# Attention scores: one wait and one signal per head instead of per pair of heads

## The chip, the cores and the metric

The kernel runs on one core of one Trainium2 chip. The metric is the device time of one execution in microseconds (us), from the first to the last instruction of the core; lower is better. Where a time of several runs is given, it is their median.

## The reference

The program is a network of two layers on x of 16 sequences, 512 tokens and 128 channels. Three of its eight parts are attention with 16 heads of 8 channels. They differ in what is added to the scores: the first adds a relative position bias and a causal mask, the second nothing, the third a causal mask alone.

```
# 1: L0_attn_a
scores = einsum('bhqd,bhkd->bhqk', q, k) / sqrt(8)
scores = scores + rel_bias
scores = where(causal, scores, -inf)
out = einsum('bhqk,bhkd->bhqd', softmax(scores), v)
# 2: L1_attn_a: no bias, no mask (k and v come from a latent of 32 channels)
# 3: L1_attn_b: q and k are rotated by position, causal mask, no bias
```

Between and behind them lie a gated recurrent block (twice), a state space scan, and a mixture of 8 experts of which each token uses 2 (twice). Layer norms stand ahead of each.

## The kernel before

All matrix products run on TensorE (PE), whose 128 rows can be used as two halves: a product over at most 64 rows uses rows 0 to 63 or rows 64 to 127. Each engine has its own instruction list, and the lists meet only in semaphores. The program is a list of phases written one behind the other; the function `attend` is one of them and runs three times. Here they are called stage A (with bias, causal), stage B (neither) and stage C (causal, no bias).

`attend` computes every score twice. One copy, S (tile `s_ps`, written by `scores_s`, L1310 to L1321), has the queries on the partitions; VectorE (DVE) takes the maximum of each of its rows (`maxima`, L1646 to L1663). The other copy, T (tile `t_ps`, written by `scores_t`, L1337 to L1371), has the keys on the partitions and already contains the subtracted maximum as two more rows of its product; ScalarE (ACT) takes its exponential (L1576) into `probs`, and `pv` (L1373) multiplies that by the values into `o_ps`.

The work is cut thus: 16 batches (sequences), 4 groups of 4 heads in each, 2 pairs of heads in a group, and NTILE tiles per pair: 4 tiles of 512 columns in stage B; in stages A and C 3 tiles, because the causal mask leaves out what lies above the diagonal: T is 512, 384, and 256 + 128 columns wide, S is 512, 128 + 384, and 256 columns. The two heads of a pair lie in the two halves of PE's rows (r = 0 and r = 1). In stage C the mask is added to T by two products of 128 columns per diagonal block (L1368), in stage A the bias by six (L1360). A step of PE's program is a group; it goes through the tiles of the pairs in order, and for each tile it issues the T products of the group g, the S products of the group three further on, a piece of `pv` of the group before, and at fixed tiles an odd job: the transpose of the maxima (`MT`), those of the outputs (`OT`, `BT`), the output projection (`WO`), and in stages B and C the products for the routing of the experts (L466, L476).

S and T each have a ring of three PSUM banks (`RING = 3`), one bank per head and tile. `bank` numbers them: head r of tile i uses bank 2 i + r modulo 3, counted on over pairs and groups. PE may write a bank once its earlier user has been read: for S that is told by `s_read` (DVE counts each head), for T by `expd` (ACT counts each head; in stage A, tile 0, by `biased`). In the other direction `t_mm` counts each head of T, and `s_mm` counts each pair of heads of S. Before the change PE waits for both banks of a pair ahead of its first product:

```
pe.wait_ge(s_read, USES_OF_GROUP * (4 * bb + g) + 2 * NTILE * pair + 2 * i + 2)
...
for r in range(2):
    t_bank_free(b, g, pair, i, r)
```

The DMA loads of the next group's q, k and values are issued by SyncE (SP), which waits on `s_mm`, `t_mm` and `v_ready` at the ends of groups. GpSimd (POOL) copies the values into place (L1257) and, in stages B and C, from the third batch on also does the routing, and from the fourth on scatters rows to DRAM by indirect DMAs (L564), four behind the values of group 0 and four behind those of group 1 of each batch.

Of the kernel before, what the change touches and what calls it, by code (L numbers as in the profile page):

```python
# [1053 lines left out]
def attend(core, x, stacks, v_dram, shift_dram, w, scale, causal, bias=None, routed=None):  # L1054
# [31 lines left out]
    GROUPS = 4 * NB  # L1086
    HALF = P // 2
    ADDED = (0,) if bias is not None else ()

    def bank(v, g, pair, i, r):  # L1090
        return (USES_OF_GROUP * (4 * v + g) + 2 * NTILE * pair + 2 * i + r) % RING

    with core.phase() as ph:
# [58 lines left out]
        def exists(b, k):  # L1152

            return not isinstance(b, int) or 4 * b + k < GROUPS
# [5 lines left out]
        @block.sync  # L1160
        def _(sp):
            def heads_of(src, bb, g, r):
                return src[ds(bb, 1), 4 * DK * g:4 * DK * (g + 1)
                           ].rearrange("a (q r d) i t -> r (a d i) q t", q=2, r=2)[r]

            def load_s(b, k):
                bb, g = spread(b, k)
                for dst, src in ((s_q, stacks[0]), (s_k, stacks[1])):
                    for r in range(2):
                        sp.dma_start(dst[HALF * r:HALF * r + ROWS, g % 2], heads_of(src, bb, g, r)  # L1170
                                     ).then_inc(s_loaded[g % 2], 16)

            def load_t(b, k):
                bb, g = spread(b, k)
                for dst, src in ((t_q, stacks[0]), (t_k, stacks[1])):
                    for r in range(2):
                        sp.dma_start(dst[HALF * r:HALF * r + ROWS, g % 2], heads_of(src, bb, g, r)
                                     ).then_inc(t_loaded[g % 2], 16)

                sp.wait_ge(m_stored[g % 2], 16 * (2 * bb + g // 2) + 16)  # L1180
                for r in range(2):
                    at = HALF * r + ROWS
                    sp.dma_start(t_q[at:at + SHIFT_ROWS, g % 2].rearrange("r q (c t) -> r (q c) t", c=4),
                                 shift_dram[ds(bb, 1), 4 * g + 2 * r:4 * g + 2 * r + 2
                                            ].rearrange("a q c r t -> (a r) (q c) t")).then_inc(t_loaded[g % 2], 16)
# [12 lines left out]
            for k in range(2, 4):  # L1198
                sp.wait_ge(s_mm, 2 * NTILE * (k - 2) + 2 * NTILE)
                load_s(0, k)  # L1200
            store_m(PREPARED, 0, 0)
            store_m(PREPARED + 1, 0, 1)
            sp.wait_ge(zeroed, 3)
            load_t(0, 0)

            def step(b, g):
                n = 4 * b + g
                if exists(b, g + 4):
                    sp.wait_ge(s_mm, 2 * NTILE * (n + 2) + 2 * NTILE)
                    load_s(b, g + 4)  # L1210
                if exists(b, g + 1):
                    if not (isinstance(b, int) and n == 0):
                        sp.wait_ge(t_mm, USES_OF_GROUP * n)
                    sp.wait_ge(v_ready, n + 1 + 1)
                    load_t(b, g + 1)
                if exists(b, g + 2):
                    store_m(use_no(b, g, "MT"), b, g + 2)

            if rt:
                rt.load(sp)  # L1220
            for b in range(2):
# [84 lines left out]
        def _(pe):  # L1306
            pe.sem_inc(pv_mm, 2)
            pe.wait_ge(zeroed, 4)

            def scores_s(b, v, k, pair, i):  # L1310
                bb, g = spread(b, k)
                if pair == 0 and i == 0:
                    pe.wait_ge(s_loaded[g % 2], 64 * (2 * bb + g // 2) + 64)
                pe.wait_ge(s_read, USES_OF_GROUP * (4 * bb + g) + 2 * NTILE * pair + 2 * i + 2)
                banks = [bank(v + k // 4, g, pair, i, r) for r in range(2)]
                for at, width, c in s_tiles[i]:
                    for r in range(2):
                        rows = slice(HALF * r, HALF * r + ROWS)
                        mm = pe.matmul(s_ps[:, banks[r], at:at + width], s_q[rows, g % 2, pair, c * P:(c + 1) * P],  # L1319
                                       s_k[rows, g % 2, pair, 0:width], start=True, stop=True)  # L1320
                mm.then_inc(s_mm, 1)  # L1321

            def t_bank_free(b, g, pair, i, r):
# [10 lines left out]
                else:  # L1334
                    pe.wait_ge(expd, USES_OF_GROUP * group + back + 1)

            def scores_t(b, v, g, pair, i):  # L1337
                if pair == 0 and i == 0:
                    pe.wait_ge(t_loaded[g % 2], 96 * (2 * b + g // 2) + 96)
                banks = [bank(v, g, pair, i, r) for r in range(2)]  # L1340
                for r in range(2):
                    t_bank_free(b, g, pair, i, r)
                for piece, (at, width, c, first) in enumerate(tiles[i]):
                    last = piece == len(tiles[i]) - 1
                    masked = causal and bias is None and first == c * P
                    parts = 3 if bias is not None and i not in ADDED else 0
                    out = [t_ps[:, banks[r], at:at + width] for r in range(2)]
                    for r in range(2):
                        rows = slice(HALF * r, HALF * r + ROWS + SHIFT_ROWS)
                        mm = pe.matmul(out[r], t_k[rows, g % 2, pair, c * P:(c + 1) * P],  # L1350
                                       t_q[rows, g % 2, pair, first:first + width],
                                       start=True, stop=not masked and not parts)
                        if last and not masked and not parts:
                            mm.then_inc(t_mm, 1)
                    for q in range(parts):
                        for k in range(2):
                            for r in range(2):
                                rows = slice(HALF * r, HALF * r + HALF)
                                done = q == 2 and k == 1
                                mm = pe.matmul(out[r], bias["flip"][rows, k],  # L1360
                                               bias["t"][q][rows, k, 2 * g + pair, first - c * P:first - c * P + width],
                                               start=False, stop=done)
                                if last and done:
                                    mm.then_inc(t_mm, 1)
                    for k in range(2 if masked else 0):
                        for r in range(2):
                            rows = slice(HALF * r, HALF * r + HALF)
                            mm = pe.matmul(out[r][:, 0:P], w["ident16"][rows, k], w["mask_t"][rows, k],  # L1368
                                           start=False, stop=(k == 1))
# [55 lines left out]
            if rt:  # L1425
                pe.matmul(misc[:, 0:E], rt.norm_w["centre"], rt.router, start=True, stop=True).then_inc(misc_mm, 1)
            for k in range(3):
                for pair, i in itertools.product(range(2), range(NTILE)):
                    scores_s(0, 0, k, pair, i)
                if k:  # L1430
                    mt(PREPARED + k - 1, 0, k - 1)

            def step(b, v, g):
                started = 4 * b + g if isinstance(b, int) else 99
                for pair, i in itertools.product(range(2), range(NTILE)):
                    at = NTILE * pair + i
                    scores_t(b, v, g, pair, i)
                    if exists(b, g + AHEAD):
                        scores_s(b, v, g + AHEAD, pair, i)
                    if pv_pieces[at] and started >= 1:  # L1440
                        pv(b, g - 1, *pv_pieces[at]) if g else pv(b - 1, 3, *pv_pieces[at])
                    if at == misc_at["MT"] and exists(b, g + 2):
# [200 lines left out]
        def _(dve):  # L1643
            dve.sem_inc(s_read, RING)

            def maxima(b, v, k, pair, i):  # L1646
                bb, g = spread(b, k)
                dve.wait_ge(s_mm, 2 * NTILE * (4 * bb + g) + NTILE * pair + i + 1)
                if causal:
                    dve.sem_inc(s_seen, 1)  # L1650
                for r in range(2):
                    for at, width, c in s_tiles[i]:
                        slot = bank(v + k // 4, g, pair, i, r)
                        scores = s_ps[:, slot, at:at + width]
# [1008 lines left out]
```

## Time and profile before

| | |
|---|---|
| median of 3 runs | 4955.57 us (4954.99 to 4962.52) |
| the profiled execution | 4948.72 us, its span 4946.9 us |
| PE, DVE, ACT, POOL busy, share of the span | 82%, 68%, 56%, 39% |
| mean granted clock of PE | 0.921 of 2.4 GHz |
| stage A, first to last exponential | 231.0 to 970.7 us |
| stage B | 2579.6 to 3354.5 us |
| stage C | 3888.5 to 4568.5 us |

The three stages together take 2195 us, 44% of the span. A group begins with the first of its 16 (stage B) or 12 (stages A and C) exponentials; the stretches of groups used below are cut there. The end of a matmul in the profile is modelled and contains the time in which its last columns run through, so that the record of a matmul is longer than the array is taken by it; what the array is taken for is read from the start of one batch of matmuls to the start of the next, where nothing was waited for.

### The profile page before, as it was taken

The page shows a single profiled execution, that of the slowest core. Times are in us where ns is not written, and L with a number is a line of the kernel's source. Part 1 is how long each engine was busy: PE and PEld are TensorE (multiplying, and loading weights), DVE is VectorE, ACT ScalarE, POOL GpSimd, SP SyncE. Part 2 cuts the span into 40 slices and gives each one's busy share as a digit, 9 for nine tenths or more (in the row PEclk, how much of TensorE's full clock was granted, in tenths as well). Part 3 has the DMA queues.
Part 4 walks back from the last instruction along what each step waited for, and adds up shares of the span by engine and source line. Part 5 has one row for each costly group of instructions (what it writes and reads, how often), then busy time and mean ns, then how long its engine had stood idle before and what let it go on. Part 6 is the DMA issues. An engine that isn't in the chain of part 4 may idle for free. (4 is left out here: it accounts for less than half of the span.)

```text
span 4946.9 us, 93216 instructions
## 1 busy us (share of the span) xinstructions
PE 4038.5 (82%) x30563; PEld 2029.7 (41%) x30564; DVE 3373.6 (68%) x7756; ACT 2786.9 (56%) x5581; POOL 1933.0 (39%) x2537
## 2 busy tenths in 40 slices
PE   7399999899677777778869899986988688888797
PEld 3144444463222222225422222225974233333696
DVE  3388888646799999995459888872126777775213
ACT  7255555477655555556748777773325365555332
POOL 3000000001477777771221444344536145444452
PEclk9699999999899999999969999998989798898898
DMA  7622222102400000100253323224655433332566
GB/s 257 158 77 76 79 76 76 48 0 102 149 27 27 27 27 27 36 18 0 82 193 86 85 81 83 81 75 135 212 199 198 123 95 92 92 92 72 169 213 196
DMA packets 500321, 487.63 MB, mean 99 GB/s; under 512 B 160194, under 2 KB 434755, under 8 KB 499808
## 3 DMA queue, kind: packets, MB, share of 16 engines
q1 hardware_dynamic: 481744, 444.87, 29.8%
q0 software_dynamic: 18160, 37.42, 2.1%
q8 instruction: 235, 3.85, 0.3%
q14 instruction: 182, 1.49, 0.1%
HBM read 322.65 MB, written 159.42 MB: 97 GB/s over the span
## 5 line engine op out<-in xcount | busy, mean ns | idle before, releaser
L1576 ACT ACTIVATE p_probs<-p_t_ps 128x512 f32<-128x512 f32 (+1 forms) x2304 | 1145.9, 549 | 655.1 <-PE p_t_ps L1360 194.9
L1382 PE MATMUL p_o_ps<-p_probs,p_v_st 128*32 128x256 f32 (+3 forms) x8704 | 751.0, 419 | 0.8 <-ACT p_probs L1576 0.6
L1662 DVE TENSOR_REDUCE p_row_max<-p_s_ps 128x1 f32<-128x512 f32 x1024 | 640.8, 680 | 92.3 <-PE p_s_ps L1319 75.4
L1350 PE MATMUL p_t_ps<-p_t_q,p_t_k 50*128 50x512 bf16 (+3 forms) x3072 | 527.9, 340 | 211.0 <-ACT p_probs L1576 103.6
L2347 POOL TENSOR_TENSOR p_dbx<-p_dtx,p_b_sb 128x512 f32<-128x512 f32 x512 | 634.6, 1268 | 148.6 <-ACT p_b_sb L2235 143.6
L2392 DVE TENSOR_TENSOR_SCAN p_state<-p_da,p_dbx 128x1024 f32<-128x1024 f32 x256 | 584.6, 2283 | 44.3 <-POOL p_dbx L2347 22.2
L1319 PE MATMUL p_s_ps<-p_s_k,p_s_q 48*128 48x512 bf16 (+3 forms) x3072 | 499.5, 347 | 100.8 <-DVE p_row_max L1659 44.3
L1659 DVE CUSTOM_DVE_ANT_0 p_tried<-p_s_ps,c_mask_row 128x512 bf16<-128x512 f32 (+3 forms) x1024 | 449.2, 486 | 144.6 <-PE p_s_ps L1319 82.6
L1659 DVE CUSTOM_DVE_ANT_0 p_tried<-p_s_ps,p_s_bias 128x512 bf16<-128x512 f32 (+3 forms) x1024 | 450.2, 486 | 124.4 <-PE p_s_ps L1319 114.7
L2184 PE MATMUL p_y_ps<-p_prod,c_ident 128*128 128x512 f32 x1024 | 520.3, 633 | 3.4 <-DVE p_gated L2409 3.4
L1257 POOL COPY p_v_st<-p_v_raw 128x128 f32<-128x128 f32 x192 | 55.9, 291 | 1118.2 <-PE p_o_ps L1382 1061.9
L1350 PEld LDWEIGHTS p_t_ps<-p_t_q,p_t_k 50*128 50x128 bf16 x3072 | 167.4, 94 | 665.4 <-ACT p_probs L1576 352.0
L761 DVE TENSOR_TENSOR p_y<-p_out_ps,p_raw 128x256 f32<-128x256 f32 x142 | 60.3, 425 | 501.0 <-PE p_out_ps L712 501.0
L773 POOL DMA_INDIRECT weighed_rows<-p_y,p_raw x284 | 271.8, 957 | 288.9 <-DVE p_y L761 244.4
L2235 ACT ACTIVATE p_b_sb<-p_b_ps 128x512 f32<-128x512 f32 x256 | 152.3, 595 | 382.8 <-PE p_b_ps L2160 360.8
L743 ACT ACTIVATE p_hidden<-p_hid_ps 128x512 f32<-128x512 f32 x284 | 169.5, 597 | 315.2 <-PE p_hid_ps L701 305.2
L2268 ACT ACTIVATE p_da<-p_dt,p_rate 128x512 f32<-128x512 f32 (+1 forms) x512 | 330.9, 681 | 17.7 <-DVE p_state L2392 16.7
L2400 DVE TENSOR_TENSOR p_prod<-p_state,p_c_ps 128x1024 f32<-128x1024 f32 x256 | 306.1, 1196 | 0.5 <-PE p_c_ps L2166 0.5
L1360 PE MATMUL p_t_ps<-p_bias_parts,c_flip 64*128 64x384 bf16 (+2 forms) x4608 | 304.7, 270 | 0.0
L2166 PE MATMUL p_c_ps<-p_bc,xn 96*128 96x512 bf16 x256 | 103.3, 404 | 242.9 <-DVE p_prod L2400 239.3
L564 POOL DMA_INDIRECT routed_rows<-p_rows,p_index x256 | 251.5, 983 | 103.3 <-issue 75.8
L1382 PEld LDWEIGHTS p_o_ps<-p_probs,p_v_st 128*32 128x32 f32 x8704 | 175.2, 109 | 271.9 <-issue 253.8
(305 smaller groups left out, 6954.0 us busy)
## 6 DMA issues: line engine op xcount, KB each, us to landing
p_wb<-in_w SPq DMA_DIRECT2D x142, 512.0 KB
p_s_q<-stack_q SPq DMA_DIRECT2D x384, 96.0 KB
p_s_k<-stack_k SPq DMA_DIRECT2D x384, 96.0 KB
p_t_q<-stack_q SPq DMA_DIRECT2D x384, 96.0 KB
p_t_k<-stack_k SPq DMA_DIRECT2D x384, 96.0 KB
mamba_inputs<-p_out SPq DMA_DIRECT2D x16, 1536.0 KB, 5.6
p_raw<-routed_rows SPq DMA_DIRECT2D x142, 130.0 KB
stack_q<-p_parts SPq DMA_DIRECT2D x48, 384.0 KB
```

Source lines behind the costliest of these rows:

```text
L1319: mm = pe.matmul(s_ps[:, banks[r], at:at + width], s_q[rows, g % 2, pair, c * P:(c + 1) * P], s_k[rows, g % 2, pair, 0:width], start=True, ...
L1350: mm = pe.matmul(out[r], t_k[rows, g % 2, pair, c * P:(c + 1) * P], t_q[rows, g % 2, pair, first:first + width], start=True, stop=not mask ...
L1360: mm = pe.matmul(out[r], bias["flip"][rows, k], bias["t"][q][rows, k, 2 * g + pair, first - c * P:first - c * P + width], start=False, sto ...
L1382: mm = pe.matmul(o_ps[32 * j:32 * j + 32, at:to], v_st[:, g % 2, c, j, :], probs[:, g % 2, j, place[c] + at - first:place[c] + to - first] ...
L1576: act.activation(exps, tile, ACT.Exp, scale=scale).then_inc(expd, 1)
L1659: read = dve.tensor_tensor_reduce(tried[:, slot, at:at + width], scores, over, 1.0, LOWEST, ALU.add, ALU.max, found)
L1662: read = dve.tensor_reduce(found, scores, X, ALU.max)
L2184: pe.matmul(y_ps[:, h], w["ident"], prod[:, n % RP, half(h)], start=(n == 0), stop=(n == STATE - 1)).then_inc(acc_mm, 1)
L2268: act.activation(da[:, n % RA, h * T + h:h * T + T], dt[:, u, h, h:T], ACT.Exp, scale=rate[:, h, n:n + 1]).then_inc(da_ready, 1)
L2347: pool.tensor_tensor(dbx[:, n % R, half(h)], dtx[:, u, h], b_sb[:, n % RB], ALU.mult).then_inc(dbx_ready, 1)
L2392: dve.tensor_tensor_scan(out=state[:, n % RS], data0=da[:, n % RA], data1=dbx[:, n % R], initial=0.0, op0=ALU.mult, op1=ALU.add).then_inc( ...
L2400: dve.tensor_tensor(prod[:, n % RP].rearrange("p (h t) -> p h t", h=2), state[:, n % RS].rearrange("p (h t) -> p h t", h=2), c_ps[:, :].un ...
```

## The change

The S products of the two heads of a pair become two calls of `scores_s`, each with a wait for its own bank, and each raises `s_mm`; `maxima` waits per head. `TURNS` says in which order PE takes the two kinds of products: with a bias (stage A) as before both heads of T, then those of S; without a bias (stages B and C) T of head 0, S of head 0, T of head 1, S of head 1. The count of every product is what it was.

```
+    TURNS = [(0, 1)] if bias is not None else [(0,), (1,)]
...
-            def scores_s(b, v, k, pair, i):
+            def scores_s(b, v, k, pair, i, r):
...
-                pe.wait_ge(s_read, USES_OF_GROUP * (4 * bb + g) + 2 * NTILE * pair + 2 * i + 2)
-                banks = [bank(v + k // 4, g, pair, i, r) for r in range(2)]
+                pe.wait_ge(s_read, USES_OF_GROUP * (4 * bb + g) + 2 * NTILE * pair + 2 * i + r + 1)
+                slot = bank(v + k // 4, g, pair, i, r)
+                rows = slice(HALF * r, HALF * r + ROWS)
                 for at, width, c in s_tiles[i]:
-                    for r in range(2):
-                        rows = slice(HALF * r, HALF * r + ROWS)
-                        mm = pe.matmul(s_ps[:, banks[r], at:at + width], s_q[rows, g % 2, pair, c * P:(c + 1) * P],
-                                       s_k[rows, g % 2, pair, 0:width], start=True, stop=True)
+                    mm = pe.matmul(s_ps[:, slot, at:at + width], s_q[rows, g % 2, pair, c * P:(c + 1) * P],
+                                   s_k[rows, g % 2, pair, 0:width], start=True, stop=True)
                 mm.then_inc(s_mm, 1)
...
-            def scores_t(b, v, g, pair, i):
+            def scores_t(b, v, g, pair, i, heads):
...
-                for r in range(2):
+                for r in heads:
                     t_bank_free(b, g, pair, i, r)
...
-                    scores_t(b, v, g, pair, i)
-                    if exists(b, g + AHEAD):
-                        scores_s(b, v, g + AHEAD, pair, i)
+                    for heads in TURNS:
+                        scores_t(b, v, g, pair, i, heads)
+                        if exists(b, g + AHEAD):
+                            for r in heads:
+                                scores_s(b, v, g + AHEAD, pair, i, r)
...
-                dve.wait_ge(s_mm, 2 * NTILE * (4 * bb + g) + NTILE * pair + i + 1)
-                if causal:
-                    dve.sem_inc(s_seen, 1)
                 for r in range(2):
+                    dve.wait_ge(s_mm, USES_OF_GROUP * (4 * bb + g) + 2 * NTILE * pair + 2 * i + r + 1)
+                    if causal:
+                        dve.sem_inc(s_seen, 1)
```

All `for r in range(2)` of `scores_t`, those of the mask products too, become `for r in heads`. SP's waits on `s_mm` are scaled to the new count and mean the same moment.

On PE in stage B, a tile in the middle of a group reads before (each row a run of like matmuls, `x2` the two heads):

```order
L1350 MATMUL p_t_ps<-p_t_q,p_t_k 128x512 x2
L1319 MATMUL p_s_ps<-p_s_k,p_s_q 128x512 x2
L1382 MATMUL p_o_ps<-p_probs,p_v_st 32x256 x4
L1350 MATMUL p_t_ps<-p_t_q,p_t_k 128x512 x2
L1319 MATMUL p_s_ps<-p_s_k,p_s_q 128x512 x2
```

The same place of the changed kernel on PE:

```order
L1350 MATMUL p_t_ps<-p_t_q,p_t_k 128x512
L1319 MATMUL p_s_ps<-p_s_k,p_s_q 128x512
L1350 MATMUL p_t_ps<-p_t_q,p_t_k 128x512
L1319 MATMUL p_s_ps<-p_s_k,p_s_q 128x512
L1382 MATMUL p_o_ps<-p_probs,p_v_st 32x256 x4
```

The S product of head 0 has moved between the two T products, so that neighbours within a head now use the same half of PE's rows.

On PE in stage C, the second tile of a pair with its mask products (L1368) reads before:

```order
L1350 MATMUL p_t_ps<-p_t_q,p_t_k 128x384 x2
L1368 MATMUL p_t_ps<-c_mask_t,c_ident 128x128 x4
L1319 MATMUL p_s_ps<-p_s_k,p_s_q 128x128 x2
L1319 MATMUL p_s_ps<-p_s_k,p_s_q 128x384 x2
L1382 MATMUL p_o_ps<-p_probs,p_v_st 32x256 x4
```

And in the changed kernel:

```order
L1350 MATMUL p_t_ps<-p_t_q,p_t_k 128x384
L1368 MATMUL p_t_ps<-c_mask_t,c_ident 128x128 x2
L1319 MATMUL p_s_ps<-p_s_k,p_s_q 128x128
L1319 MATMUL p_s_ps<-p_s_k,p_s_q 128x384
L1350 MATMUL p_t_ps<-p_t_q,p_t_k 128x384
L1368 MATMUL p_t_ps<-c_mask_t,c_ident 128x128 x2
L1319 MATMUL p_s_ps<-p_s_k,p_s_q 128x128
L1319 MATMUL p_s_ps<-p_s_k,p_s_q 128x384
L1382 MATMUL p_o_ps<-p_probs,p_v_st 32x256 x4
```

Here a whole head (T, its masks, S) has come to stand ahead of the other.

## Rows read from the trace of the kernel before

**Rows 1.** Stages A, B, C: length, PE, PEld, DVE, ACT, POOL busy (instructions), PE clock, DMA.
```profile
231.00:971.00 740.00, 678.85 (x9404) 356.27 (x9408) 642.83 (x2423) 388.89 (x799) 18.50 (x63) 1.00 0.28 74
2580.00:3354.50 774.50, 702.29 (x5978) 217.20 (x5976) 663.56 (x1192) 598.95 (x1281) 298.36 (x655) 0.96 0.30 81
3888.50:4568.50 680.00, 576.18 (x7008) 255.51 (x7006) 491.77 (x2168) 407.55 (x1021) 295.39 (x648) 0.90 0.34 92
```

**Rows 2.** The same view: the four groups of batch 10 in stage B.
```profile
3061.70:3074.18 12.48, 10.32 (x95) 3.33 (x93) 10.58 (x19) 9.50 (x22) 7.19 (x18) 1.00 0.35 98
3074.18:3087.04 12.86, 12.10 (x99) 3.51 (x97) 11.03 (x21) 9.91 (x23) 6.55 (x10) 0.87 0.33 91
3087.04:3098.35 11.31, 10.67 (x91) 2.88 (x89) 10.74 (x20) 8.68 (x16) 6.46 (x17) 1.00 0.26 68
3098.35:3110.46 12.11, 11.39 (x103) 4.19 (x103) 11.02 (x21) 9.63 (x21) 1.31 (x6) 1.00 0.27 74
```

**Rows 3.** The same view: the four groups of batch 10 in stage C.
```profile
4305.80:4316.95 11.15, 7.88 (x109) 3.60 (x107) 6.91 (x31) 6.51 (x19) 6.65 (x17) 1.00 0.28 81
4316.95:4331.61 14.66, 12.38 (x115) 5.09 (x115) 9.09 (x41) 6.89 (x20) 7.50 (x12) 0.65 0.31 90
4331.61:4340.39 8.78, 8.22 (x109) 3.38 (x107) 8.02 (x36) 5.66 (x12) 6.08 (x16) 1.00 0.38 102
4340.39:4350.18 9.79, 8.85 (x119) 4.48 (x117) 8.20 (x37) 6.74 (x17) 1.40 (x5) 1.00 0.32 84
```

**Rows 4.** PE in order of time, a tile of stage B: start, us, what.
```profile
3002.41 0.39 PE L1350 MATMUL p_t_ps<-p_t_q,p_t_k 50*128 50x512 bf16 x2
3002.63 0.38 PE L1319 MATMUL p_s_ps<-p_s_k,p_s_q 48*128 48x512 bf16 x2
```

**Rows 5.** PE's weight loads at the same place of stage B.
```profile
3002.42 0.10 PEld L1319 LDWEIGHTS p_s_ps<-p_s_k,p_s_q 48*128 48x128 bf16 x2
```

**Rows 6.** Groups by line and shape, 2750 to 3200 us (stage B): busy us, mean ns of one.
```profile
L1319 PE MATMUL p_s_ps<-p_s_k,p_s_q 48*128 48x512 bf16 x582 | 117.4, 398 | 8.2 <-DVE p_row_max L1662 5.4 <-issue 0.2
```

**Rows 7.** PE in order of time, three tiles of a pair in stage C.
```profile
4201.89 0.39 PE L1350 MATMUL p_t_ps<-p_t_q,p_t_k 50*128 50x512 bf16 x2
4202.10 0.29 PE L1368 MATMUL p_t_ps<-c_mask_t,c_ident 64*128 64x128 bf16 x4
4202.22 0.40 PE L1319 MATMUL p_s_ps<-p_s_k,p_s_q 48*128 48x512 bf16 x2
...
4203.33 0.34 PE L1350 MATMUL p_t_ps<-p_t_q,p_t_k 50*128 50x384 bf16 x2
4203.50 0.28 PE L1368 MATMUL p_t_ps<-c_mask_t,c_ident 64*128 64x128 bf16 x4
4203.61 0.38 PE L1319 MATMUL p_s_ps<-p_s_k,p_s_q 48*128 48x128 bf16 x4
...
4204.50 0.28 PE L1350 MATMUL p_t_ps<-p_t_q,p_t_k 50*128 50x256 bf16 x2
...
4204.73 0.22 PE L1350 MATMUL p_t_ps<-p_t_q,p_t_k 50*128 50x128 bf16 x2
```

**Rows 8.** Waits, 2750 to 3200 us (stage B): total us, times, longest.
```profile
PEld p_t_ps L1350 <- ACT p_probs L1576: 96.1, 188, 1.0
```

**Rows 9.** Waits, 4060 to 4460 us (stage C).
```profile
ACT p_probs L1576 <- PE p_t_ps L1368: 91.7, 143, 2.4
PEld p_t_ps L1350 <- ACT p_probs L1576: 80.8, 117, 2.6
```

**Rows 10.** Order of time around a scatter of stage C; idle before in brackets.
```profile
4223.36 0.27 PE L1368 MATMUL p_t_ps<-c_mask_t,c_ident 64*128 64x128 bf16 x4
...
4226.21 0.87 ACT L1576 ACTIVATE p_probs<-p_t_ps 128x384 f32<-128x384 f32 x2 [2.97 <-remote]
4223.23 0.97 POOL L564 DMA_INDIRECT routed_rows<-p_rows,p_index  x1 [0.30 <-issue]
```

**Rows 11.** DVE's separate wait ahead of a maximum, all three stages: count and ns.
```profile
L1650 DVEq EVENT_SEMAPHORE  x768: 21/21/21, 199.2 to 4539.1; - x192
```

More of the change, by code:

```diff
@@ L1198, in _ @@
             for k in range(2, 4):
-                sp.wait_ge(s_mm, 2 * NTILE * (k - 2) + 2 * NTILE)
+                sp.wait_ge(s_mm, USES_OF_GROUP * (k - 2) + USES_OF_GROUP)
                 load_s(0, k)
@@ L1208, in step @@
                 if exists(b, g + 4):
-                    sp.wait_ge(s_mm, 2 * NTILE * (n + 2) + 2 * NTILE)
+                    sp.wait_ge(s_mm, USES_OF_GROUP * (n + 2) + USES_OF_GROUP)
                     load_s(b, g + 4)
@@ L1308, in _ @@
             pe.wait_ge(zeroed, 4)
-            def scores_s(b, v, k, pair, i):
+            def scores_s(b, v, k, pair, i, r):
                 bb, g = spread(b, k)
-                if pair == 0 and i == 0:
+                if pair == 0 and i == 0 and r == 0:
                     pe.wait_ge(s_loaded[g % 2], 64 * (2 * bb + g // 2) + 64)
-                pe.wait_ge(s_read, USES_OF_GROUP * (4 * bb + g) + 2 * NTILE * pair + 2 * i + 2)
-                banks = [bank(v + k // 4, g, pair, i, r) for r in range(2)]
+                pe.wait_ge(s_read, USES_OF_GROUP * (4 * bb + g) + 2 * NTILE * pair + 2 * i + r + 1)
+                slot = bank(v + k // 4, g, pair, i, r)
+                rows = slice(HALF * r, HALF * r + ROWS)
                 for at, width, c in s_tiles[i]:
-                    for r in range(2):
-                        rows = slice(HALF * r, HALF * r + ROWS)
-                        mm = pe.matmul(s_ps[:, banks[r], at:at + width], s_q[rows, g % 2, pair, c * P:(c + 1) * P],
-                                       s_k[rows, g % 2, pair, 0:width], start=True, stop=True)
+                    mm = pe.matmul(s_ps[:, slot, at:at + width], s_q[rows, g % 2, pair, c * P:(c + 1) * P],
+                                   s_k[rows, g % 2, pair, 0:width], start=True, stop=True)
                 mm.then_inc(s_mm, 1)
@@ L1335, in t_bank_free @@
                     pe.wait_ge(expd, USES_OF_GROUP * group + back + 1)
-            def scores_t(b, v, g, pair, i):
-                if pair == 0 and i == 0:
+            def scores_t(b, v, g, pair, i, heads):
+                if pair == 0 and i == 0 and 0 in heads:
                     pe.wait_ge(t_loaded[g % 2], 96 * (2 * b + g // 2) + 96)
                 banks = [bank(v, g, pair, i, r) for r in range(2)]
-                for r in range(2):
+                for r in heads:
                     t_bank_free(b, g, pair, i, r)
@@ L1347, in scores_t @@
                     out = [t_ps[:, banks[r], at:at + width] for r in range(2)]
-                    for r in range(2):
+                    for r in heads:
                         rows = slice(HALF * r, HALF * r + ROWS + SHIFT_ROWS)
@@ L1356, in scores_t @@
                         for k in range(2):
-                            for r in range(2):
+                            for r in heads:
                                 rows = slice(HALF * r, HALF * r + HALF)
@@ L1365, in scores_t @@
                     for k in range(2 if masked else 0):
-                        for r in range(2):
+                        for r in heads:
                             rows = slice(HALF * r, HALF * r + HALF)
@@ L1427, in _ @@
             for k in range(3):
-                for pair, i in itertools.product(range(2), range(NTILE)):
-                    scores_s(0, 0, k, pair, i)
+                for pair, i, r in itertools.product(range(2), range(NTILE), range(2)):
+                    scores_s(0, 0, k, pair, i, r)
                 if k:
@@ L1436, in step @@
                     at = NTILE * pair + i
-                    scores_t(b, v, g, pair, i)
-                    if exists(b, g + AHEAD):
-                        scores_s(b, v, g + AHEAD, pair, i)
+                    for heads in TURNS:
+                        scores_t(b, v, g, pair, i, heads)
+                        if exists(b, g + AHEAD):
+                            for r in heads:
+                                scores_s(b, v, g + AHEAD, pair, i, r)
                     if pv_pieces[at] and started >= 1:
```

## The prediction

> **What bounds the kernel now.** I read the views from the large to the small. The table of stretches [rows 1] shows the three attention stages: no engine is busy all the time, PE is busiest in each (679 of 740, 702 of 774, 576 of 680 us), DVE next in A (643) and B (664), ACT well below. The part of the program outside these stages is not touched. So a stage is a loop of three engines with small rings between them, and its time is read from single groups [rows 2, 3]. In stage B the third group takes 11.31 us, in which PE's records leave 0.64 us free and DVE's 0.57. In stage C the third group takes 8.78 us with 0.56 free on PE, the fourth 9.79 with 0.94. The first two groups of a batch in C are longer (11.15 and 14.66) with the same work; the granted clock of the second is 0.65, so about 0.70 of it ran at 1.2 GHz.
>
> The list of waits says what PE stands for when it stands: in B 96.1 us of 450 before a T product, for an exponential to free a bank [rows 8], in C 80.8 of 400 [rows 9]; and in C ACT in turn waits 91.7 of 400 for the T products. With three banks and a pair at a time, PE refills only when two of the three are free, and the third lies idle. That is what the change takes away.
>
> Now what a product takes of PE. The record of an S product of 512 columns lasts 0.398 us [rows 6], but two of them together show 0.38, and from the start of the T pair to that of the S pair behind it are 0.22 us [rows 4]. The reader is to see two things here: the two heads of a pair run side by side in the two halves of PE's rows, and a record ends about 0.39 - 0.22 = 0.17 us after the array has been free for the next.
>
> **Part 1: order of the products, stages B and C.** T0 and S0 are the same head and so the same half; one has to end before the other starts, and so have T1 and S1. Only S0 and T1 are neighbours in different halves. If they run side by side, a tile takes T + max(T, S) + S where it took T + S for both heads: the longer of the two is added once.
> - B: T and S take 0.22 each, so +0.22 a tile. The first tile of a group has no `pv` behind it, and its S1 runs beside the next T0: seven times 0.22 = 1.54 us a group.
> - C, from starts to starts [rows 7]: T with its masks takes 0.33 (4201.89 to 4202.22), 0.28 (4203.33 to 4203.61) and, for the third tile, 0.23 + 0.06 + 0.11 = 0.40 (4204.50 to 4204.73, then a quarter of 0.22 for 128 columns, and the masks as from 4203.50 to 4203.61). S is shorter each time (0.22, 0.06 + 0.17, 0.12, estimates by columns). So +1.01 a pair, 2.02 a group, less 0.22 for the first tile's S1: 1.80 us.
>
> What hides it is PE's free time. A group grows by what is added less what was free. Free is at least what the records leave, and at most 0.17 us more for each tile, if PE stood once in each (1.36 a group in B, 1.02 in C), since its records run over. I take the middle between both ends, as nothing in the rows puts it nearer to one.
> - B [rows 2]: left free 2.16, 0.76, 0.64, 0.72. Growth 0, 0 to 0.78, 0 to 0.90, 0 to 0.82; middle 0 + 0.39 + 0.45 + 0.41 = 1.25 a batch, times 16 = 20 us (0 to 40).
> - C, third and fourth group [rows 3]: 0.22 to 1.24 and 0 to 0.86; middle 0.73 + 0.43.
> - C, first and second group: 3.27 and 2.28 are left free, but not for work. While POOL sends its scatters, ACT waits 2.97 us, until 4226.21, for a T tile whose last matmuls began at 4223.36, and the row names no engine of the core as the releaser [rows 10]. PE does not deliver in that time, and it would not deliver more products either. Without it 0.30 is free in the first group: growth 0.48 to 1.50, middle 0.99. For the second, at two clocks, I take 0 to 1.80, middle 0.90.
> - C together 0.73 + 0.43 + 0.99 + 0.90 = 3.05 a batch, times 16 = 49 us (4 to 86).
>
> **Part 2: the waits per head.** The earlier release of a bank gives time back only where PE has nothing to do; that is the free time already spent above. The new wait of S1 stands ahead of `pv` and the next tile's T0 on PE, so ACT would wait for it; but it asks for no more than the old one did, the first head of the tile before. T0 and S0 ask for one bank less. SP's loads wait for the same moment as before.
>
> DVE's waits double; in A and C each is an instruction of its own, of 21 ns, 768 times [rows 11]. The second one is passed while the first head is being read, and costs nothing; with that cover gone it is 768 x 0.021 = 16 us. I take 0, because DVE has free time in every group of rows 2 and 3.
>
> **Part 3: stage A.** T stays in pairs. S of the second tile goes from (128, 128), (384, 384) to 128, 384, 128, 384: the 384 of the first head and the 128 of the second still run side by side, the last 384 starts one 128 later, 0.06 us [rows 7]. That is 128 pairs x 0.06 = 8 us if PE is on the chain and 0 if not; PE is 92% busy there [rows 1], so I take 4.
>
> **The sum.** 20 + 49 + 4 = 73 us on the profiled 4948.7, which is 5022. The runs' median lies 6.9 above that execution, so 5029; by the bounds +4 to +134, on the median 4960 to 5090.
>
> One rule of the Trainium skill would add to this. [rows 5] show S's weights being loaded at 3002.42, 0.01 us after T's matmuls began in the same halves, and S's matmuls follow T's without a gap [rows 4]: the load of one product hides under its neighbour. "TensorE: Matmul & The Clock Gate", Part 3 on packing, says that weight loads overlap running matmuls only in other row groups; by that, the neighbours in one half would pay each load. The trace does not agree.
>
> **The rivals.**
> - *The halves don't run side by side* (0.07): T1 waits for its own bank when S0 starts. Then a tile adds T and S: 8 x 0.44 = 3.52 a group in B, 3.16 in C (1.01 + 0.57 a pair), which is 64 x (1.98 + 1.36) = 214 more, 5243. Against it: ACT, which frees the bank, is busy 77% and 60% of the time [rows 1].
> - *Loads show* (0.03): two loads of 0.10 a tile [rows 5], 0.20 x 64 x (8 + 6) = 179 more, 5208. This is the page's rule above.
> - *The clock stays up* (0.12): 0.70 of C's second group, 10.2 us, ran at 1.2 GHz, behind a stretch in which PE stood [rows 3]. Fuller running keeps it at 2.4; of the 5.1 us that this could give, half lies in the scatter's stall. 13 batches (the fourth on) x 2.6 = 34 less: 4995. The same page says that idleness throttles the clock and activity releases it; the fall behind a stall agrees, and whether the new order is active enough no row shows.
> - *Faster* (0.13): the long first and second groups are a matter of banks and not of the scatter. Then the earlier release takes away, say, half of what they have over the third and fourth: 0.96 in B, 3.62 in C [rows 2, 3], times 13 = 60, against growth in the third and fourth groups of 16 x (0.86 + 1.16) + 4 = 36: 24 less, 4932. It decides where the 2.97 us [rows 10] shrink. For it: ACT's long waits in C. Against it: such a wait has no engine as its releaser.
> - *No change* (0.10): the growth stays at its lower ends, since every record is followed by a stop: +4, 4960.
>
> **How the numbers follow.** The forecast, 4960 to 5090 with 5029 as its middle, has 0.55. Slower in all: 0.55 + 0.07 + 0.03 + 0.12 = 0.77. Within 0.2% (10 us, about what a measurement of this kernel can tell from no change) 0.10, faster 0.13. The range goes from 4935, which lets out half of the faster cases, to 5120, which lets out the cases of lost overlap.
>
> **What would show it.** In the changed profile the third group of a batch in C takes about 9.5 us instead of 8.78, in B about 11.8 instead of 11.31. In order of time, T1 starts with S0, and S1 about 0.22 us behind them. DVE and ACT wait less for banks and more for PE; PE's waits for ACT [rows 8, 9] nearly go. Stage A stays within 8 us. The prediction is wrong if PE's waits shrink and the groups don't grow: then PE had more room than its records say; or if C's first two groups shorten, which would put their length down to banks or the clock.

## The result, and the profile after

The changed kernel takes 4989.11 us (median of 10 runs, 4975.69 to 5003.64), the kernel before 4958.51 beside it (10 runs): a ratio of 1.0061, 95% interval 1.0047 to 1.0075. It is slower by 0.6%, 31 us; 73 were forecast. The profiled execution takes 4986.26 us, 37.5 more than that of before.

The table of stretches of the changed kernel, stages A, B and C (length, PE, PEld, DVE, ACT and POOL busy with instructions, PE's clock, DMA), to be read against [rows 1]:

```profile
228.00:968.00 740.00, 679.11 (x9412) 364.76 (x9416) 642.88 (x2423) 388.89 (x799) 18.67 (x63) 1.00 0.28 74
2572.40:3324.50 752.10, 729.73 (x5979) 224.31 (x5975) 658.33 (x1192) 592.96 (x1281) 299.53 (x655) 0.98 0.31 84
3854.40:4605.00 750.60, 722.41 (x7007) 345.50 (x7004) 491.98 (x2168) 409.16 (x1021) 296.44 (x648) 0.79 0.30 83
```

The small total hides two large parts. From first to last exponential, A goes from 739.7 to 739.3 us, **B falls by 22.8** (774.9 to 752.1) and **C grows by 70.7** (680.0 to 750.6). Some 10 us are saved ahead of the stages (3, 4 and 4 us before the first exponentials of A, B and C), so that the whole execution grows by 37.5. And the clock moved with them: in B from 0.96 to 0.98, in C from 0.90 to 0.79.

The same view, the four groups of batch 10 (counted from 0) in B and then in C, against [rows 2, 3]:

```profile
3040.90:3053.19 12.29, 11.31 (x95) 3.44 (x93) 10.51 (x19) 9.45 (x24) 7.14 (x19) 1.00 0.35 96
3053.19:3065.57 12.38, 12.30 (x99) 3.88 (x98) 11.11 (x22) 9.70 (x25) 6.78 (x10) 1.00 0.35 98
3065.57:3076.83 11.26, 11.17 (x93) 2.96 (x90) 10.71 (x20) 8.58 (x17) 6.44 (x17) 1.00 0.27 69
3076.83:3088.76 11.93, 11.60 (x103) 4.15 (x102) 10.87 (x21) 9.58 (x22) 1.25 (x5) 1.00 0.28 74
...
4321.10:4332.45 11.35, 9.60 (x112) 4.76 (x110) 7.24 (x33) 6.62 (x20) 6.70 (x17) 0.98 0.34 94
4332.45:4349.04 16.59, 16.59 (x114) 7.64 (x113) 9.01 (x39) 6.91 (x21) 7.84 (x11) 0.50 0.31 86
4349.04:4362.41 13.37, 13.37 (x110) 5.45 (x107) 8.01 (x35) 5.75 (x13) 5.71 (x16) 0.61 0.22 58
4362.41:4372.37 9.96, 9.84 (x120) 5.38 (x118) 8.08 (x37) 6.76 (x18) 1.45 (x5) 1.00 0.36 93
```

In this batch of B no group is longer than before, and the second no longer has a part at 1.2 GHz; over batches 3 to 14, which have scatters and a next batch to prepare, its clock was below 0.9 in 10 of 12 before and is in 2 of 12 now. In C the second group runs at 1.2 GHz throughout (0.50) and most of the third does too. From the rows, the time at 1.2 GHz in this batch is 2 x 0.35 x 14.66 = 10 us before and 16.59 + 2 x 0.39 x 13.37 = 27 after; on average over the 12 batches it is 10 and 24. The fourth group, at 2.4 GHz, costs only 0.17 more. So the first reading is that C's loss sits in the clock behind the stall, the time in which PE and ACT stand during the scatters, and PE's records leave no idle time there.

The waits, 2743 to 3193 us (B) and then 4027 to 4427 us (C): us, times, longest. They stand against [rows 8, 9]:

```profile
PEld p_t_ps L1350 <- ACT p_probs L1578: 92.3, 195, 1.5
...
ACT p_probs L1578 <- PE p_t_ps L1368: 160.3, 126, 3.2
...
PEld p_t_ps L1350 <- ACT p_probs L1578: 54.0, 93, 2.4
```

PE in order of time, first a tile of B and then, in C, what lies around a stall (brackets: idle before):

```profile
3068.18 0.39 PE L1350 MATMUL p_t_ps<-p_t_q,p_t_k 50*128 50x512 bf16 x2
3068.40 0.39 PE L1319 MATMUL p_s_ps<-p_s_k,p_s_q 48*128 48x512 bf16 x2
...
4329.39 0.39 PE L1350 MATMUL p_t_ps<-p_t_q,p_t_k 50*128 50x512 bf16 x1
...
4331.52 0.39 PE L1350 MATMUL p_t_ps<-p_t_q,p_t_k 50*128 50x512 bf16 x1 [1.41 <-issue]
...
4337.97 0.60 PE L1350 MATMUL p_t_ps<-p_t_q,p_t_k 50*128 50x512 bf16 x1
...
4338.58 0.63 PE L1319 MATMUL p_s_ps<-p_s_k,p_s_q 48*128 48x512 bf16 x1
4339.02 0.60 PE L1350 MATMUL p_t_ps<-p_t_q,p_t_k 50*128 50x512 bf16 x1
...
4339.64 0.63 PE L1319 MATMUL p_s_ps<-p_s_k,p_s_q 48*128 48x512 bf16 x1
4340.19 1.50 PE L1382 MATMUL p_o_ps<-p_probs,p_v_st 128*32 128x384 f32 x8
```

Three things are to be seen. In B the program says T0 S0 T1 S1, but both T products start at 3068.18 and both S at 3068.40, as in [rows 4]: by the recorded starts T1 goes ahead of S0, which waits for its half, and the pair is kept. The tile's `pv` starts 0.54 us behind T0 in both kernels, so PE loses nothing. "TensorE: Matmul & The Clock Gate" of the Trainium skill, Part 3, says that matmuls start strictly in program order; this trace does not agree. The signals, though, do come in the program's order: T1's is raised behind S0's, so that the two signals of a T pair in B lie 0.25 us apart (median of the semaphore events) where they lay 0.03 apart before.

The second thing is in C. During POOL's scatters, T1 comes 2.13 us behind T0 (4329.39 and 4331.52): the pair is split, and in the group behind, at 1.2 GHz, a whole head runs behind the other. From T0 to `pv` that tile takes 4340.19 - 4337.97 = 2.22 us. The same tile of the kernel before, also at 1.2 GHz, takes 4325.06 - 4323.88 = 1.18:

```profile
4323.88 0.61 PE L1350 MATMUL p_t_ps<-p_t_q,p_t_k 50*128 50x512 bf16 x2 [1.26 <-ACT p_probs L1576]
4324.26 0.44 PE L1368 MATMUL p_t_ps<-c_mask_t,c_ident 64*128 64x128 bf16 x4
4324.47 0.65 PE L1319 MATMUL p_s_ps<-p_s_k,p_s_q 48*128 48x512 bf16 x2
4325.06 1.51 PE L1382 MATMUL p_o_ps<-p_probs,p_v_st 128*32 128x384 f32 x8
```

The third thing is the last of the three tiles of a pair in C, at 2.4 GHz, first before, then in the changed kernel:

```profile
4342.65 0.28 PE L1350 MATMUL p_t_ps<-p_t_q,p_t_k 50*128 50x256 bf16 x2
4343.26 0.64 PE L1382 MATMUL p_o_ps<-p_probs,p_v_st 128*32 128x256 f32 x8
...
4364.61 0.28 PE L1350 MATMUL p_t_ps<-p_t_q,p_t_k 50*128 50x256 bf16 x1
4364.85 0.29 PE L1350 MATMUL p_t_ps<-p_t_q,p_t_k 50*128 50x128 bf16 x2
4365.46 0.64 PE L1382 MATMUL p_o_ps<-p_probs,p_v_st 128*32 128x256 f32 x8
```

Here T1 does not come forward all the way: it starts 0.24 us behind T0 (at 4364.85, where one of the two products is the second piece of T0), and the tile takes 0.85 us up to `pv` and not 0.61. At 2.4 GHz the median distance from T0 to T1 is 0.01 us in the first tile, where two masks and S0 stand between them in the program, 0.18 in the second, with four products between, and 0.24 in the third, with six. Before the change it is under 0.01 in all three.

### The profile page after: what moved, and what is told of

The parts are those of the page before. It is cut to its first block and busy times, and to the rows that moved or that the text cites. A ratio compares the mean times of both kernels' runs of the same rounds, so it can differ in the third digit from the quotient of the medians.

```text
span 4984.5 us, 93218 instructions
## 1 busy us (share of the span) xinstructions
PE 4241.8 (85%) x30563; PEld 2143.3 (43%) x30564; DVE 3364.6 (68%) x7756; ACT 2783.0 (56%) x5581; POOL 1937.5 (39%) x2537
## 5 line engine op out<-in xcount | busy, mean ns | idle before, releaser
L1382 PE MATMUL p_o_ps<-p_probs,p_v_st 128*32 128x256 f32 (+3 forms) x8704 | 768.5, 428 | 1.1 <-ACT p_probs L1578 0.6
L1350 PE MATMUL p_t_ps<-p_t_q,p_t_k 50*128 50x512 bf16 (+3 forms) x3072 | 666.0, 348 | 111.1 <-DVE p_probs L1675 51.7
L1319 PE MATMUL p_s_ps<-p_s_k,p_s_q 48*128 48x512 bf16 (+3 forms) x3072 | 695.5, 353 | 46.7 <-DMA p_s_k<-stack_k 20.3
L1350 PEld LDWEIGHTS p_t_ps<-p_t_q,p_t_k 50*128 50x128 bf16 x3072 | 204.5, 95 | 589.5 <-ACT p_probs L1578 315.7
L1319 PEld LDWEIGHTS p_s_ps<-p_s_k,p_s_q 48*128 48x128 bf16 x3072 | 237.9, 100 | 217.0 <-DVE p_row_max L1664 118.3
```

The lines of the kernel that those rows point to most:

```text
L1319: mm = pe.matmul(s_ps[:, slot, at:at + width], s_q[rows, g % 2, pair, c * P:(c + 1) * P], s_k[rows, g % 2, pair, 0:width], start=True, sto ...
L1382: mm = pe.matmul(o_ps[32 * j:32 * j + 32, at:to], v_st[:, g % 2, c, j, :], probs[:, g % 2, j, place[c] + at - first:place[c] + to - first] ...
```

## The experiments

Each kernel is the changed one with the edit shown, where nothing else is said. A ratio is to the kernel before on the same chip. Stages are read from first to last exponential, in one profiled execution; the same code read 749.3 to 754.4 us in B in five kernels, so a difference of some 5 us between stages is not told from none.

### Pairs everywhere, S's waits per head

```
-    TURNS = [(0, 1)] if bias is not None else [(0,), (1,)]
+    TURNS = [(0, 1)]
```

> The waits, signals and calls of S per head as in the changed kernel, but the pair order in every stage: both heads of T, then S of head 0, S of head 1. Theory 'order': what stage B won (774.9 to 752.1 us) and what stage C lost (680.0 to 750.6) both come from taking the heads in turns, so that here B is within 5 us of 775 and C within 5 of 680, and the time within 10 us of the kernel before, 4955. Rival 'waits': the win of stage B comes from S no longer waiting for two banks at once; then B is near 752 here with C near 680, about 4935. Third: the loss of C comes from the second wait and event of VectorE per pair; then C is near 750 here, about 5000.

4935.62 us, ratio 0.9939 (0.9922 to 0.9955). Stages B and C:

```profile
2572.90:3343.10 770.20, 711.56 (x5978) 219.06 (x5976) 661.52 (x1192) 599.12 (x1280) 298.35 (x655) 0.95 0.30 82
3874.80:4547.30 672.50, 570.88 (x7008) 263.06 (x7006) 486.74 (x2168) 407.54 (x1021) 295.32 (x648) 0.91 0.34 93
```

The time is 32 us below that of before on the same chip (4967.84), where the theory "order" allowed 10: S's own waits are a gain, and VectorE's second waits cost nothing that shows. Where the 32 us lie is less sure. The two profiled executions show 4.6 us in B, 7.5 in C and some 8 ahead of the stages' first exponentials; but B of the unchanged code read 774.9 in one execution and 771.2 in another, and C with this order reads 678.9 in the next kernel. Most of B's win and all of C's loss came with the turns.

### Turns in stage B alone

```
+    TURNS = [(0, 1)] if causal else [(0,), (1,)]
```

> Turns in stage B alone (no mask), pair order in stages A and C, waits of S per head everywhere. If the stages do not act on each other, B is as in the changed kernel (752 us) and C as in the kernel before (680): 4989 - 71 = 4918, that is 0.8% faster than before. Rival: C's loss is not of the order but of the waits per head; then C stays near 750 and the time near 4989.

4916.61 us, ratio 0.9899 (0.9882 to 0.9915); B 754.4, C 678.9. The stages add up: 4918 was expected.

### S of the other half between the T products

```
+    FLIP = bias is None
...
-                rows = slice(HALF * r, HALF * r + ROWS)
+                h = 1 - r if FLIP else r
+                rows = slice(HALF * h, HALF * h + ROWS)
...
-                        found = row_max[:, g % 2, r, pair, c:c + 1]
+                        found = row_max[:, g % 2, 1 - r if FLIP else r, pair, c:c + 1]
```

> Turns as in the changed kernel in stages B and C, but the S product taken behind T of head 0 is that of head 1 and the other way round (its bank, its place in the maxima too), so that neighbours in program order are always in different halves of the rows. Theory 'same half' (C loses because S of a head stands behind T of the same head, in the same rows, and keeps T of the other head from its partner): C goes back to about 680 us, B stays at 752 or falls by some us more: about 4915. Rival 'spread' (C loses because T of the second head comes later at all, whatever stands ahead of it, and its mask products with it): C stays near 750 and the time near 4989.

4897.32 us, ratio 0.9861 (0.9845 to 0.9877). Stages B and C:

```profile
2572.00:3313.70 741.70, 712.75 (x5979) 219.98 (x5975) 658.01 (x1192) 592.55 (x1281) 299.11 (x655) 0.97 0.31 85
3843.90:4514.50 670.60, 618.34 (x7007) 323.27 (x7004) 486.12 (x2168) 406.56 (x1021) 295.94 (x648) 0.87 0.34 93
```

The turns are the same, T1 comes as late in the program, and C's loss is gone. So "spread" falls: what hurts C is S of the same half between the T products. B gains 10 us more. The low clock is not gone, though: over batches 3 to 14 C runs at 1.2 GHz for some 13 us a batch here (10 before, 24 in the changed kernel), and still takes less time than before.

### Stage C without scatters, before and changed

These two kernels leave out most scatters of C and the last phase, which needs them; one is made from the kernel before, the other from the changed one, and each ran once.

```
-                    rt.scatter(pool, b - 3, 0, 4)
+                    if not causal:
+                        rt.scatter(pool, b - 3, 0, 4)
```

The same for the second four; the waits on the scatters' completion go with them.

> The kernel before without the scatters of the first 13 batches of stage C, and without the phase of the experts behind stage C, which needs them; stage C is read from first to last exponential. Theory 'clock': the scatters of a batch make PE stand, the clock falls behind that, and the length of groups 1 and 2 of a batch in C (11.15 and 14.66 us) is that stall and that clock. Then groups of 8.3, 9.0, 8.8 and 9.8 us at full clock, 36 a batch, C about 590 us. Rival 'banks': these groups are long because of their work and waits, and C stays above 660.

> The changed kernel without the scatters of the first 13 batches of stage C and without the phase behind stage C, as the other one. Theory 'clock': C's loss of 70.7 us is 17 us a batch more at 1.2 GHz behind the stall of the scatters; without the stall only what the order costs at full clock is left, 0.46 us in the second and 0.17 in the third and fourth groups, about 1 us a batch: C 10 to 25 us longer than that of the kernel before without scatters. Rival 'order': the order costs PE's time in C at any clock, about 4 us a batch, and the difference stays 50 to 70 us.

Stage C and the third group of batch 10, first of the kernel before:

```profile
3889.30:4468.90 579.60, 527.98 (x7007) 242.32 (x7006) 487.56 (x2168) 409.31 (x1021) 194.77 (x544) 0.99 0.35 95
...
4270.76:4279.53 8.77, 8.21 (x109) 3.38 (x107) 8.01 (x36) 5.66 (x12) 6.06 (x16) 1.00 0.36 95
```

and of the changed kernel:

```profile
3853.60:4450.40 596.80, 588.47 (x7006) 298.29 (x7003) 482.32 (x2168) 406.22 (x1021) 193.69 (x544) 0.98 0.35 93
...
4248.76:4258.00 9.24, 9.21 (x111) 4.27 (x107) 7.92 (x36) 5.55 (x12) 6.35 (x16) 1.00 0.38 100
```

The difference is 17 us, within the 10 to 25 of "clock". So of C's 70.7 us the order costs 17 without a stall, and some 54 need the scatters. The first groups of before shrink from 11.15 and 14.66 to 8.38 and 9.48: 100 us of C go with the scatters in the kernel before, 154 in the changed one. The stall and the clock behind it are what differs in these groups; the scatters' transfers and POOL's time went too, and were not taken apart from them.

### Pairs, or turns, in the second group of C alone

```
-                    for heads in TURNS:
+                    for heads in [(0, 1)] if causal and g == 1 else TURNS:
```

The other kernel has `g != 1`.

> The changed kernel with the pair order in the second group of each batch of stage C alone, whose first products PE issues during the stall of the scatters; turns in the other three groups and in stage B. Theory 'what PE does behind the stall decides how long the clock stays at 1.2 GHz': the second group is as with pairs (14.4 us at 0.65 where it is 16.6 at 0.50), the third runs at full clock (9.24), and C is that of the pair order with per-head waits, 672.5, plus what the turns cost at full clock in the other groups (8.85 - 8.36, 9.24 - 8.75, 9.96 - 9.77, together 1.17 a batch, 19 us): about 691. Rival: the turns of the other groups keep the clock down as well; C stays above 730.

> The counterpart: turns in the second group of each batch of stage C alone, pairs in the other three. By the same theory most of the loss of C comes back: the second group is 16.6 us at 0.50 and the third starts at 1.2 GHz (12 to 13 us instead of 8.75), C about 672.5 + 12 x (2.3 + 3.7) = 745. Rival: the pair order of the third group ends the low clock at once; then only the second group is longer, C about 672.5 + 12 x 2.3 = 700. If the loss lay in the turns of all groups alike, C would be near 690.

One run each: 4912.84 and 4935.86 us, against 4948.44 of before (median of 7). C takes 682.6 and 700.3. Second and third group of batch 9 with pairs in the second:

```profile
4239.03:4253.08 14.05, 11.52 (x113) 5.02 (x114) 8.47 (x37) 6.90 (x20) 7.48 (x11) 0.64 0.36 92
4253.08:4262.32 9.24, 9.21 (x109) 4.27 (x107) 7.92 (x36) 5.55 (x12) 6.06 (x16) 1.00 0.39 102
```

and of batch 9 with turns in the second alone:

```profile
4260.01:4276.59 16.58, 16.05 (x114) 7.25 (x114) 9.04 (x39) 6.90 (x21) 7.86 (x11) 0.55 0.32 85
4276.59:4287.28 10.69, 10.34 (x109) 3.98 (x107) 7.88 (x35) 5.66 (x13) 5.66 (x16) 0.74 0.29 76
```

Pairs in this one group take away 68 us of the loss. The counterpart was half a miss: 700 is the rival's number, but not for the rival's reason. The third group does start at 1.2 GHz, in 6 of 12 batches; in the other 6 the clock came back as with pairs.

### T apart, S behind both

```
                     for heads in TURNS:
                         scores_t(b, v, g, pair, i, heads)
-                        if exists(b, g + AHEAD):
-                            for r in heads:
-                                scores_s(b, v, g + AHEAD, pair, i, r)
+                    for r in range(2 if exists(b, g + AHEAD) else 0):
+                        scores_s(b, v, g + AHEAD, pair, i, r)
```

> T of head 0 with its wait, T of head 1 with its wait, then S of head 0 and of head 1: each bank of T is waited for by its own head, but no S stands between the two T products. Theory 'same half' (S0 between T0 and T1 keeps the heads apart): C about 675, as with pairs, B between 754 and 770. Rival 'own waits' (T of head 0 starts as soon as its bank is free, T of head 1 is late by the stall, and a pair once apart stays apart): C near 750, as in the changed kernel.

One run: 4915.23 us against 4948.44. Stages B and C:

```profile
2573.80:3323.50 749.70, 714.21 (x5978) 221.66 (x5975) 658.11 (x1192) 592.44 (x1281) 299.61 (x655) 0.99 0.31 84
3855.30:4533.10 677.80, 620.68 (x7007) 294.27 (x7003) 487.64 (x2168) 404.65 (x1021) 296.42 (x648) 0.89 0.34 92
```

B has the whole win of the changed kernel without any S between, so the win is T's own wait. In C a pair is split here too, but PE in order of time shows what then happens:

```profile
4290.56 0.60 PE L1350 MATMUL p_t_ps<-p_t_q,p_t_k 50*128 50x512 bf16 x1
...
4291.71 0.61 PE L1350 MATMUL p_t_ps<-p_t_q,p_t_k 50*128 50x512 bf16 x1 [0.33 <-ACT p_probs L1577]
4291.72 0.60 PE L1319 MATMUL p_s_ps<-p_s_k,p_s_q 48*128 48x512 bf16 x1
```

T1 is 1.15 us late, but S0 stands behind it in the other half and runs beside it. In the changed kernel S0 stands ahead of T1, and T1 and S1 follow alone. C takes 677.8 us.

### T waits for both banks, S between

```
-                for r in heads:
+                for r in range(2 if 0 in heads else 0):
                     t_bank_free(b, g, pair, i, r)
```

> The changed kernel's order, T0 S0 T1 S1, but PE waits for both banks of T ahead of T0, as before the change; it closes a square with three kernels: T's waits together or apart, S behind both T products or between them. Stage B: theory 'the win of B is T's own wait' says 770 here, as with pairs (T apart without S between gave 749.7, pairs 770.3). Rival 'order' says 750. Stage C: theory 'the stall splits the pair, and with S between, a split pair leaves nothing to run beside it' says that T1 never stands back here, so that the pair stays together and the clock comes back as with pairs: C about 672.5 + 19 (the turns at full clock) = 691. Rival 'S between T0 and T1 alone' says 750, as in the changed kernel. The sum by both theories 4947, by both rivals 4987.

5005.45 us, ratio 1.0117 (1.0063 to 1.0170). Stages B and C, then second to fourth group of batch 6 in C:

```profile
2570.00:3337.20 767.20, 711.29 (x5979) 218.42 (x5976) 661.64 (x1192) 598.83 (x1281) 298.32 (x655) 0.95 0.30 82
3869.60:4609.40 739.80, 666.29 (x7008) 326.82 (x7004) 493.36 (x2168) 411.32 (x1021) 295.20 (x648) 0.81 0.31 84
...
4142.70:4159.54 16.84, 15.29 (x113) 7.19 (x113) 8.86 (x37) 7.01 (x21) 7.84 (x11) 0.50 0.30 86
4159.54:4175.37 15.83, 15.49 (x109) 6.20 (x107) 8.39 (x35) 5.90 (x13) 5.71 (x17) 0.50 0.25 68
4175.37:4188.45 13.08, 12.65 (x119) 6.19 (x117) 8.24 (x36) 6.86 (x18) 1.42 (x5) 0.70 0.20 48
```

For B the theory holds: 767, so the win needs T's own wait. For C it falls. The pair is not held apart by a late bank here: behind the stall both T of 512 columns start together again. C still takes 740. Most batches take 45 us, as the theory said, but in three (6, 9 and 12) the clock stays low through three groups and the batch takes 57. The first batch of C, which has no scatter, stays low as well and takes 50.1 instead of 36.1. So a late bank is not needed for the low clock to last. The order alone still keeps T1 behind T0 in the second and third tiles, by 0.28 and 0.41 us at 1.2 GHz.

The third group's clock in stage C, counted over batches 3 to 14:

| order in the second group of C | third group below 0.9 |
|---|---|
| before; pairs; pairs in the second group; S of the other half between; T apart, S behind | 0 of 12 each |
| T0 S0 T1 S1, changed kernel | 9 of 12 |
| the same in the second group alone | 6 of 12 |
| the same with T waiting for both banks | 3 of 12 |

### Two attempts to go further

Both are made from the kernel with S of the other half between the T products. The first has pairs in the second group of C:

```
-                    for heads in TURNS:
+                    for heads in [(0, 1)] if causal and g == 1 else TURNS:
```

> The kernel with S of the other half between the T products, and the pair order in the second group of stage C. There the second group took 14.5 us (15.7 in two batches) at a clock of 0.56 against 14.3 at 0.65 to 0.76 with pairs; if the order in this group sets the clock, C falls by 3 to 8 us from 670.6 and the time to about 4891 us. Rival: the clock behind the stall does not depend on it, C stays at 670 and the time at 4897.

4894.31 us, ratio 0.9888 (0.9868 to 0.9909); C 671.3. It gave nothing over 670.6: the rival holds.

The other half's order in stage A too:

```
-    FLIP = bias is None
+    FLIP = True
...
-                                    else bias["s"][:, 4 * g + 2 * pair + r, T - width:T])
+                                    else bias["s"][:, 4 * g + 2 * pair + (1 - r if FLIP else r), T - width:T])
```

`TURNS` is `[(0,), (1,)]` in all stages.

> The order with S of the other half between the T products in stage A as well, where T has six products of the bias behind each diagonal block of a head; stages B and C as in the kernel with that order (741.7 and 670.6 us, 4897 together with 739.4 for stage A). Theory 'own waits' (T of a head that waits for its own bank alone starts earlier, which gave stage B 18 to 29 us): A falls by 5 to 15 us, to about 730, the time to about 4888. Rival: in stage A the heads are held apart by the bias products (some 12 behind each other in one half), so that PE's time grows: A 745 to 770, the time 4905 to 4930.

5027.64 us, ratio 1.0170 (1.0151 to 1.0188). Stage A, in the table of stretches:

```profile
229.10:1107.20 878.10, 877.79 (x9399) 512.40 (x9397) 654.34 (x2423) 406.41 (x799) 18.66 (x63) 0.99 0.24 63
```

and a tile of it in order of time:

```profile
706.31 0.28 PE L1352 MATMUL p_t_ps<-p_t_q,p_t_k 50*128 50x256 bf16 x1
706.43 0.82 PE L1362 MATMUL p_t_ps<-p_bias_parts,c_flip 64*128 64x256 bf16 x6
...
707.39 0.27 PE L1352 MATMUL p_t_ps<-p_t_q,p_t_k 50*128 50x256 bf16 x1
```

A grows by 139 us, far more than either theory said, at full clock and with no idle time in PE's records. T1 starts 1.08 us behind T0: over the many bias products of one head it does not come forward as it did over S0 in B, and each head runs alone. The cost that Part 1 feared is real, where more work of the same half stands between.

## Why the prediction was wrong

**The direction was right, by luck; the size was not.** The failed step is Part 1's "a tile takes T + max(T, S) + S", the addition that carried 69 of the 73 us. In B it added nothing and the stage became faster; in C it added about a third of what was forecast, and most of the loss came from a term that the sum did not have.

- *B, +20 forecast, -22.8 measured.* T1 starts with T0 and not with S0, so nothing is added: the third group takes 11.26 and not 11.8. What Part 2 gave no more than the free time, T's own wait, is worth 15 to 21 us: 770.3 to 749.7 with S behind, 767.2 to 752.1 with S between. Some 13 of the 20.6 us lie in the second group, behind the scatters, which takes 13.48 us on average over 12 batches with pairs and 12.39 with T apart. Its clock falls below 0.9 in all 12 with pairs and in none with T apart, but that the clock makes the difference is not shown: with S of the other half it fell in 7 of the 12, and the group took 12.44.
- *C, +49 forecast, +70.7 measured.* Part 1 put 0.33, 0.28 and 0.40 us on the three tiles of a pair. Measured from T0 to `pv` at 2.4 GHz they grew by 0.01, 0.18 and up to 0.24. At full clock the order adds 17 us in all: 0.47 + 0.04 + 0.47 + 0.18 us a batch (from 8.38, 9.48, 8.77 and 9.78 to 8.84, 9.52, 9.24 and 9.96) where 3.05 stood in the sum; the third group, forecast at 9.5, takes 9.24. The rest, some 54 us, is the missing term: on average 14 us more a batch at 1.2 GHz, in the second and third groups, where the third tile grows by 0.40 us (1.07 to 1.47) and PE's records leave no free time to hide it.
- *The clock* was a rival with the wrong sign. It was priced as a gain in C; in B the clock did rise, and C lost. In C's second group PE's records leave no idle time, 16.59 of 16.59 us, and the clock stays at 0.50. "TensorE: Matmul & The Clock Gate" of the Trainium skill, Part 1, says that activity releases the throttle; in this group a PE without a gap did not bring the clock back.
- *Halves not side by side*, the rival at 0.07, came in part, and less by a late bank than by the order: not in B, but in two of C's three tiles, in the first tile behind a stall (2.22 us instead of 1.18), and in stage A when its heads were put in turns.
- *The waits* that were to vanish did not: PE for ACT 96.1 to 92.3 us in B, 80.8 to 54.0 in C. ACT's for PE in C rose from 91.7 to 160.3, as forecast in direction.
- *A sum was off:* the lower ends of C's groups, 0.22 and 0.48 us a batch, make 11 us and not 4, so that the lower bound and the "no change" rival stood 7 us too low.
- *Held:* stage A (-0.4, forecast 0 to 8), VectorE's second waits (nothing), and S's weights, whose loads cost no gap: S follows T by 0.22 us in B as before.

**What stays open.** The runs show that S of the same half between the two T products makes the low clock last into the third group, in 18 of 36 batches of three kernels, and that without it the clock came back by then in all 60 batches of five. They don't show how, nor why it lasts in some batches and not in others under one order (9, 6 and 3 of 12). Nor do they show why T1 comes forward over three products and only in part over four or six.

## What to carry to other kernels

Where two products share the array by row halves, let each product's neighbour in the program be of the other half: with the same waits and the same turns this was worth 2.0% (ratios 1.0061 and 0.9861 to the kernel before). Wait per bank for what the next engine is waiting for, here T, and price a reordering at both clock levels, above all in the stretch behind a stall. Where many products of one half follow each other, as with the bias, keep the heads in pairs: turns cost stage A 139 us.

## What the runs showed of the hardware

- By its recorded start, a matmul can go ahead of an earlier one that waits for its row half: T1 with T0 at 3068.18, S0 at 3068.40. It went ahead of three products in C's first tile, but stayed 0.18 and 0.24 us behind with four and six. Its signal still comes behind S0's.
- PE's records can be without a gap at 1.2 GHz for 27 us (batch 10 of C). With T waiting for both banks, three groups in a row (16.84, 15.83 and 13.08 us) ran wholly or in part at that clock.
- Without the scatters stage C of the kernel before takes 100 us less of 680, more than any order of the products gave or took in that stage.
